# One megakernel on one core: four result buffers in the experts' stage, and a regrouped attention iteration with its correlation in two banks

**Profile.** One profiled execution on the slowest core, in us unless ns is written; L12 is line 12 of the kernel. 1 busy time (PEld: TensorE's weight loads), 2 busy tenths in 40 slices (PEclk: granted clock), 3 DMA queues, 4 the chain that ended last, 5 costly groups with the idle time before them and its releaser, 6 DMA issues.

```text
span 461.6 us, 8677 instructions
## 1 busy us (share of the span) xinstructions
PE 442.0 (96%) x2412; PEld 320.1 (69%) x2412; DVE 282.9 (61%) x920; ACT 229.8 (50%) x551; POOL 254.5 (55%) x328
## 2 busy tenths in 40 slices
PE   7899999999999999889999999999999999999997
PEld 3545455555555464444888889889899999888885
DVE  3678998898789776277823364443344444139875
ACT  4457777666667753752223336544555556322220
POOL 2455565565556535715677359888857500057770
PEclk9999999999999999999999999999999999999999
DMA  6246545544456220123996589889889652248983
GB/s 223 94 147 215 185 160 179 177 171 160 160 165 225 91 92 23 47 91 111 350 346 241 197 296 315 296 280 316 308 252 314 229 183 100 93 145 264 296 294 117
DMA packets 41452, 91.74 MB, mean 199 GB/s; under 512 B 5056, under 2 KB 5184, under 8 KB 41408
## 3 DMA queue, kind: packets, MB, share of 16 engines
q1 hardware_dynamic: 33984, 61.83, 39.0%
q0 software_dynamic: 7424, 29.37, 19.5%
HBM read 49.76 MB, written 41.42 MB: 198 GB/s over the span
## 4 chain that ended last, share of the span: by engine, by line
PE 57%; DVE 11%; DMA 11%; ACT 8%; issue 6%; POOL 6%; DVEq 0%; SPq 0%; ACTq 0%; POOLq 0%
PE bank L520 29%; DMA y_rows<-xg_sb 7%; PE bank L568 7%; POOL x_slots L1341 6%; PE bank L532 3%; ACT arena L860 3%; DVE bank L1055 3%; PE bank L744 3%; PE bank L646 2%; DVE arena L1014 2%; PE bank L644 2%; PE bank L540 2%; PE bank L667 2%; DMA x_slots<-spare,pos_i 2%; PE bank L578 2%
## 5 line engine op out<-in xcount | busy, mean ns | idle before, releaser
L520 PE MATMUL bank<-ring,xgT_hi 128*128 x376 | 69.5, 283 | 0.7 <-DVE xgT_lo L1123 0.7
L520 PEld LDWEIGHTS bank<-ring,xgT_hi 128*128 128x128 f32 x376 | 61.2, 190 | 4.9 <-issue 1.1
L520 PE MATMUL bank<-ring,xgT_lo 128*128 x188 | 53.2, 283 | 0.0
L1123 DVE TENSOR_TENSOR xgT_lo<-bank,xgT_hi 128x512 fp32r<-128x512 f32 x47 | 32.4, 691 | 30.1 <-ACT xgT_hi L922 27.0
L938 ACT COPY xg_sb<-bank 128x512 f32<-128x512 f32 x47 | 27.9, 593 | 29.6 <-DMA y_rows<-xg_sb 24.2
L1213 DVE TENSOR_TENSOR act_both<-bank,silu_sb 128x128 f32<-128x128 f32 x47 | 13.7, 291 | 43.4 <-ACT silu_sb L927 43.4
L1368 POOL DMA_INDIRECT x2T<-y_rows,pos_i x16 | 16.5, 1030 | 43.1 <-DMA y_rows<-xg_sb 38.5
L520 PE MATMUL bank<-tokens_hi,shgu_hi 128*128 128x512 f32 x96 | 37.5, 390 | 0.0
L520 PE MATMUL bank<-tokens_hi,shgu_lo 128*128 128x512 f32 x96 | 37.4, 389 | 0.0
L520 PE MATMUL bank<-x2T_lo,shgu_hi 128*128 128x512 f32 x96 | 37.3, 389 | 0.0
L568 PE MATMUL bank<-const_sb,arena 96*128 96x64 f32 x256 | 31.6, 277 | 4.6 <-DVE arena L1014 2.4
(11 more groups left out here) (180 smaller groups left out, 1133.8 us busy)
## 6 DMA issues: line engine op xcount, KB each, us to landing
x_slots<-x2T SPq DMA_DIRECT2D x47, 256.0 KB, 3.4
y_rows<-xg_sb SPq DMA_DIRECT2D x47, 256.0 KB, 3.3
x2T<-x_slots SPq DMA_DIRECT2D x39, 256.0 KB, 4.7
x2T<-w_experts POOLq DMA_DIRECT2D x8, 768.0 KB, 5.9
spare<-w_experts POOLq DMA_DIRECT2D x8, 768.0 KB, 7.0
resid<-x SPq DMA_DIRECT2D x16, 256.0 KB, 2.8
arena<-ctx SPq DMA_DIRECT2D x16, 256.0 KB, 3.0
x_rows<-arena SPq DMA_DIRECT2D x16, 256.0 KB, 2.0
```

Of the source, the lines that this page charges most:

```text
L520: last = mm(ps, a[i], b[k], start=start and n == 0, stop=stop and n == len(terms) - 1)
L1123: tt(dst, src, hi.bitcast(F32), ALU.subtract).then_inc(done, 1)
```

**Starting point.**

| what | value |
|---|---|
| time, median of 3 runs | 464.6 us (463.09 to 465.47) |
| profiled execution, its own time | 463.46 us |
| span of the profile | 461.6 us |
| TensorE (PE) busy | 442.0 us, 96% |
| VectorE (DVE) busy | 282.9 us, 61% |
| ScalarE (ACT) busy | 229.8 us, 50% |
| GpSimd (POOL) busy | 254.5 us, 55% |
| mean granted TensorE clock | 0.996 |

**Computes.**

```python
def reference(x, ctx, gate_w, w_gate_up, w_down, sh_gate_up, sh_down):   # x, ctx: (32, 64, 512) f32
    # attention by autocorrelation: 8 heads of 64 channels, 64 positions, topk = 8
    q, k = layernorm(x), ctx
    corr = ifft(fft(q) * conj(fft(k))).real          # along the 64 positions
    w, idx = top_k(corr, 8); w = softmax(w)
    out = sum_i w[i] * v[min(idx[i] + pos, 63)]      # v = ctx
    x = x + out
    # mixture of experts: 2048 tokens, hidden 512, 16 experts of 128, top 2, and a shared one of 512
    h = layernorm(x)
    shared = (silu(h @ Sg.T) * (h @ Su.T)) @ Sd.T
    routed = sum over the token's two experts of p_e * ((silu(h @ Ge.T) * (h @ Ue.T)) @ De.T)
    return x + shared + routed
```

**Change tried.** The results of the experts go round four buffers in place of two; the two new ones lie over constants that only the attention and the routing use, which are padded by 13 columns and reordered for it. In the attention:

- the correlation goes into halves of two banks, each with its own signal; maxima, exponentials, marks and mask are taken half by half,
- the "rest" product of the lags is no longer between the "first" products on TensorE but behind the spectrum of x, and goes into the bank of the transposes,
- the "rest" spectrum of the context goes, for pairs from 2 on, into the second bank of the lags' first products, once VectorE has read it,
- the router's products and the context's "first" products change places,
- VectorE's mean and variance (BATCH_NORM_AGGREGATE) stand apart from their BATCH_NORM_STATS2, with other work between them,
- GpSimd negates the maxima ahead of the root of pair n - 2.

```diff
-    ("minus_half", 1), ("eps", 1), ("minus_one", 1),
+    ("minus_half", 1), ("eps", 1), ("minus_one", 1), ("aligned", 13),
...
+YO = 4
         y_out = [xg_sb[:, i * D:(i + 1) * D] for i in range(2)]
+        y_out += [const_sb[:, SMALL + i * D:SMALL + (i + 1) * D] for i in range(2)]
...
-        ps_rest, ps_in0, ps_in1, ps_corr, ps_T, ps_w0, ps_w1, ps_out = bank
+        ps_corr1, ps_in0, ps_in1, ps_corr0, ps_T, ps_w0, ps_w1, ps_out = bank
+        ps_rest = ps_T
+        def ctx_rest_bank(p):
+            return ps_rest if p < 2 else ps_w[1]
+        def lags_of(k):
+            return ps_corr[k][:, 0:D // 2].rearrange("p (s l) -> p s l", l=L)
...
# TensorE
-                            at = c * P + s * L
-                            last = mm(ps_corr[:, at:at + L], products_in[s][0:EVEN, c * P:(c + 1) * P], C["corr"][0:EVEN, :],
+                            at = c % 2 * P + s * L
+                            last = mm(ps_corr[c // 2][:, at:at + L], products_in[s][0:EVEN, c * P:(c + 1) * P], C["corr"][0:EVEN, :],
                                       start=True, stop=True)
-                    last.then_inc(corr_psum, 1)
+                        if c % 2:
+                            last.then_inc(corr_psum, 1)
...
-                if live(n, 1):
-                    pe.wait_ge(ctx_lo_ready, n + 2)
-                    split_sequences(ps_in, matrices_halves, ctx_halves).then_inc(ctx_first_psum, 1)
                 if parts_at(n):
...
+                if live(n, 1):
+                    pe.wait_ge(ctx_lo_ready, n + 2)
+                    split_sequences(ps_in, matrices_halves, ctx_halves).then_inc(ctx_first_psum, 1)
                 if live(n, -1):
                     pe.wait_ge(lagwT_ready, n)
                     lag_sequences((0, 1), 0, True, False)
-                    wait(pe, ctx_rest_ready, min(n + 1, PAIRS))
-                    for k in range(2):
-                        mm(ps_rest[:, :], lag_matrices[k][:, P:2 * P], lag_halves[0], start=k == 0, stop=False, skip_group_check=True)
                     pe.wait_ge(lagwT_lo_ready, n)
                     lag_sequences((0,), 1, False, True).then_inc(w_first_psum, 1)
-                    mm(ps_rest[:, :], lag_matrices[0][:, P:2 * P], lag_halves[1], start=False, stop=True, skip_group_check=True).then_inc(w_rest_psum, 1)
                 if live(n, 1):
                     each_sequence(x_banks(n + 1), C["first"], xn, EVEN).then_inc(x_spectrum, 1)
-                    wait(pe, w_rest_ready, n)
-                    split_product(ps_rest[:, :], of_halves(matrices_halves, lambda w: w[:, P:2 * P]), ctx_halves,
+                if live(n, -1):
+                    for k in range(2):
+                        mm(ps_rest[:, :], lag_matrices[k][:, P:2 * P], lag_halves[0], start=k == 0, stop=False, skip_group_check=True)
+                    mm(ps_rest[:, :], lag_matrices[0][:, P:2 * P], lag_halves[1], start=False, stop=True, skip_group_check=True).then_inc(w_rest_psum, 1)
+                if live(n, 1):
+                    if n >= 1:
+                        pe.wait_ge(out_products_ready, n)
+                    split_product(ctx_rest_bank(n + 1)[:, :], of_halves(matrices_halves, lambda w: w[:, P:2 * P]), ctx_halves,
                                   True, True).then_inc(ctx_rest_psum, 1)
...
# VectorE
                 if live(n, 0):
-                    dve.wait_ge(corr_psum, n + 1)
-                    for s in range(SEGS):
-                        last = nc.vector.max(tops[:, s], lags[:, s])
-                    last.then_inc(maxima_ready, 1)
+                    maxima(n, 0)
+                if live(n, -2):
+                    mean_and_variance(1, n - 2)
+                if live(n, 0):
+                    maxima(n, 1)
...
                     tt(out_prod[0], ps_w[0][:, :], ctx_first[p % 3][0], ALU.mult)
+                if live(n, 2):
+                    mean_and_variance(0, n + 2)
+                if live(n, -1):
                     tt(out_prod[1], ps_w[1][:, :], ctx_first[p % 3][1], ALU.mult).then_inc(out_products_ready, 1)
...
-                    stt(lagw, ps_corr[:, :], TAKEN, expz, ALU.is_equal, ALU.mult).then_inc(masked, 1)
+                    for k in range(2):
+                        cols = slice(k * D // 2, (k + 1) * D // 2)
+                        dve.wait_ge(lags_marked, 2 * n + 1 + k)
+                        stt(lagw[:, cols], ps_corr[k][:, 0:D // 2], TAKEN, expz[:, cols], ALU.is_equal, ALU.mult).then_inc(masked, 1)
...
# GpSimd
-                if live(n, -2):
-                    root(1, n - 2)
                 if live(n, 0):
...
+                if live(n, -2):
+                    root(1, n - 2)
...
# ScalarE, the experts' results
-                wait(act, y_stored[j % 2], 16 * (j // 2))
-                copy(y_out[j % 2], ps_y[j % 2][:, :]).then_inc(y_ready, 1)
+                wait(act, y_stored[j % YO], 16 * (j // YO))
+                copy(y_out[j % YO], ps_y[j % 2][:, :]).then_inc(y_ready, 1)
```

More of the change, by code:

```diff
@@ L122 @@
 CONSTANTS = [
-    ("minus_half", 1), ("eps", 1), ("minus_one", 1),
+    ("minus_half", 1), ("eps", 1), ("minus_one", 1), ("aligned", 13),
     ("first", P), ("rest", P), ("context", 2 * P),
-    ("corr", L), ("out_first", L), ("out_rest", P),
-    ("identity", P), ("earlier", P), ("ones", P), ("count", P), ("tile_edge", E),
+    ("corr", L), ("out_first", L), ("out_rest", P), ("earlier", P), ("ones", P),
+    ("identity", P), ("count", P), ("tile_edge", E),
     ("router", E),
 ]
-EARLY = 3 + 4 * P
+SMALL = 16
+EARLY = SMALL + 4 * P
 def constants():
@@ L140, in constants @@
         "router": (p[:, None] % GW == np.arange(E)[None, :]), "minus_half": np.full((P, 1), -0.5), "eps": np.full((P, 1), EPS),
-        "minus_one": np.full((P, 1), -1.0),
+        "minus_one": np.full((P, 1), -1.0), "aligned": np.zeros((P, 13)),
     }
@@ L183, in build @@
             at += width
-        lag_columns = const_sb[:, 3:3 + 2 * P]
+        lag_columns = const_sb[:, SMALL:SMALL + 2 * P]
         resid = sb("resid", [P, PAIRS * D])
@@ L259, in build @@
         y_out = [xg_sb[:, i * D:(i + 1) * D] for i in range(2)]
+        y_out += [const_sb[:, SMALL + i * D:SMALL + (i + 1) * D] for i in range(2)]
+        assert SMALL + 2 * D == sum(w for n, w in CONSTANTS[:[n for n, _ in CONSTANTS].index("identity")]) and len(y_out) == YO
         xgT_halves = [[half[:, i * D:(i + 1) * D] for half in (xgT_hi, xgT_lo)] for i in range(2)]
@@ L322, in build @@
         bank = [stack.enter_context(nc.psum_tensor(f"bank{i}", [P, D], F32)) for i in range(8)]
-        ps_rest, ps_in0, ps_in1, ps_corr, ps_T, ps_w0, ps_w1, ps_out = bank
-        ps_in, ps_w = (ps_in0, ps_in1), (ps_w0, ps_w1)
+        ps_corr1, ps_in0, ps_in1, ps_corr0, ps_T, ps_w0, ps_w1, ps_out = bank
+        ps_in, ps_w, ps_corr = (ps_in0, ps_in1), (ps_w0, ps_w1), (ps_corr0, ps_corr1)
+        ps_rest = ps_T
         def x_banks(p):
             return ps_w if p < 2 else ps_in
+        def ctx_rest_bank(p):
+            return ps_rest if p < 2 else ps_w[1]
+        def lags_of(k):
+            return ps_corr[k][:, 0:D // 2].rearrange("p (s l) -> p s l", l=L)
         ps_xgT, ps_gu, ps_y, ps_actT = bank[1:3], bank[6:8], bank[3:5], bank[5]
@@ L380, in build @@
         y_ready = sem("y_ready")
-        y_stored = [sem("y_stored0"), sem("y_stored1")]
+        y_stored = [sem(f"y_stored{i}") for i in range(YO)]
         y_gathered = [sem(f"y_gathered{i}") for i in range(YTILES)]
@@ L495, in store_y @@
                 sp.wait_ge(y_ready, j + 1)
-                sp.dma_start(y_rows[j * P:(j + 1) * P, :], y_out[j % 2]).then_inc(y_stored[j % 2], 16)
+                sp.dma_start(y_rows[j * P:(j + 1) * P, :], y_out[j % YO]).then_inc(y_stored[j % YO], 16)
             all_scattered(sp)
@@ L563, in iteration @@
                     pe.wait_ge(products_ready, n + 1)
-                    wait(pe, masked, n)
+                    wait(pe, masked, 2 * n)
                     for c in range(KB):
                         for s in range(2):
-                            at = c * P + s * L
-                            last = mm(ps_corr[:, at:at + L], products_in[s][0:EVEN, c * P:(c + 1) * P], C["corr"][0:EVEN, :],
+                            at = c % 2 * P + s * L
+                            last = mm(ps_corr[c // 2][:, at:at + L], products_in[s][0:EVEN, c * P:(c + 1) * P], C["corr"][0:EVEN, :],
                                       start=True, stop=True)
-                    last.then_inc(corr_psum, 1)
+                        if c % 2:
+                            last.then_inc(corr_psum, 1)
                 if n == PAIRS:
@@ L575, in iteration @@
                     wait(pe, x2T_ready, n - 2)
+                    if n == 1:
+                        pe.wait_ge(ctx_rest_ready, 2)
                     for c in range(KB):
@@ L584, in iteration @@
                     shared_half(0, 1, 0, range(2, 3))
-                if live(n, 1):
-                    pe.wait_ge(ctx_lo_ready, n + 2)
```

(74 more changed lines are left out.)

**Predicted.** VectorE and TensorE were taken to share the attention's limit, TensorE to pace the experts. Gains of 0.5 (plain iterations), 2 (router) and 1.5 us (experts) made 4 us, less a little for start and end: 461.0 us, range 456.5 to 465.0.

**Outcome.** Run time went down by 1.4%.

The changed kernel takes 457.16 us (median of 4 runs, 457.01 to 457.51) where the kernel before took 463.85 us in the same series: 6.7 us less, ratio 0.9855 with a 95% interval of 0.9814 to 0.9895.

What follows compares the result with a forecast made beforehand.

Steps and rivals of the forecast that it cites:

- the sum: Whole kernel: 0.5 us from plain iterations, 2 us from router ones, 1.5 us from the experts, 4 us in all.
- The term of the experts, 1.5 us: Experts' stage: TensorE sets the pace and waits 2.4 us in all; four buffers remove most of that, 1.5 us.
- A plain iteration gains 0 to 0.1 us: Attention iterations without router work: TensorE returns to the next correlation as before; ten iterations gain 0.5 us together.
- the 10.2 us it started from: Attention: time of a plain iteration from correlation to correlation, against 11.1 us for one with router work.
- the strongest way to the other side: Attention's last output product waits for GpSimd, 0.4 us in each of sixteen iterations, experts give nothing: 467 us or more; slower by over 0.5%: 0.10.
- The new bank removes that wait: Plain attention iteration: the context's rest product no longer awaits ScalarE's copy of the lags' rest through a shared bank.
- A router iteration gains 0.3 us: Attention iterations with router work: two rest products, 0.66 us, leave the chain, less 0.3 us given back; six times, 2 us.
- gains 0.4 us at the correlation: Plain attention iteration: VectorE gains 0.4 us at the correlation, then waits for the transposed lags all the same.
- VectorE is busy some 9.5 us: Attention: VectorE's busy time in each iteration, plain or router, taken as limiting what reordering can win.
- The bound of some 0.7 us: Attention: no reordering can win much over 0.7 us an iteration, because of VectorE's busy time.
- A little: Start and end of the kernel: an unsized deduction from the 4 us gain, leading to 461 us.
- the 2.5 of the sum: Attention's share of the forecast gain: 0.5 us from plain iterations plus 2 us from router ones.

**Why the prediction was right on direction and range, and short on the experts.**

The forecast was 461.0 us, in a range of 456.5 to 465.0; 457.16 us came, 6.7 us less than before, where the sum had 4 us or less. The main cause is the experts' stage: with four result buffers ScalarE no longer waits for the stores, and TensorE gets through the 47 tiles in 121.93 us in place of 125.96, 4.0 us less. With the four buffers and the attention untouched the kernel took 459.86 us against 463.68 us. The attention comes second: its iterations are 3.4 us shorter in all where the granted clock stays at 1.00 (from VectorE's first RECIPROCAL to its last 154.49 us with the changed attention and three buffers, against 157.89 us with the old one and only the context's bank moved, which left the iterations as they were). With the attention's part alone the kernel took 461.63 us against 463.68 us, but its runs had the lower clocks; at equal mean clocks it was some 3 to 5 us faster than the kernel before. Some 0.9 us goes back at the end.

- **The term of the experts, 1.5 us, was mis-sized: 4.0 us.** The step was that TensorE sets the pace in the stage and waits only 2.4 us in all. The mechanism was right: ScalarE no longer waits the 24.2 us for stores, and of that only a small part had reached TensorE. But TensorE's waits as the trace names them were taken for its loss. One stall of 2.22 us in ScalarE is booked as 0.21 us of waiting on TensorE and put off its next tile by 0.4 us. Between the first and the last SiLU, TensorE stood idle for 1.8 us before and 0.05 us after, and its busy time for the same 911 records of products fell from 124.13 to 121.88 us: more than half of the loss was booked as busy time. The Trainium skill, page "Perfetto Trace Analysis", section "Identifying the Most-Contended Engine", says that the busy share of matmuls is no good measure of how near TensorE is to its limit, because pipelined instructions look smaller in the trace. The trace agrees that the share misleads: it was 98.5% in the stage before, and the pace still had 3.2% to give.
- **That the stores' return was the cause is shown.** With three buffers the tiles take 121.89 us, with four 121.93, with two 126.19, the attention being the changed one in all three.
- **A plain iteration gains 0 to 0.1 us: right for most, 0.11 us** (10.04 to 9.93), though the 10.2 us it started from was read at the one plain iteration that is longer than the others. There the time from correlation to correlation fell from 10.19 to 9.94 us. Directly behind two router iterations a plain one became 0.08 to 0.10 us longer. The reason given for TensorE was right: the lags' rest product comes late, and its copy, GpSimd's product and the last output product still follow. What the prediction named as the strongest way to the other side, the last output product waiting for GpSimd, is in the trace too, at 0.3 us an iteration; it did not make the iteration longer, since the old chain had been longer still. With the rest products put ahead of the spectrum of x the iteration falls to 9.44 us and the kernel to 450.20 us.
- **"The new bank removes that wait", said of the chain of a plain iteration: true of the wait, and without worth by itself.** With that bank alone the kernel took 464.26 us against 463.04 us (ratio 0.9986 to 1.0042), and a plain iteration 10.04 us as before. I had read one chain through ScalarE's exponentials to its copy of the lags' rest, and a second one of nearly equal length led from the same exponentials to VectorE's marks.
- **A router iteration gains 0.3 us: right, 0.40 and 0.23 us** in the two kinds. The two rest products that stood between the lags' first products did hold VectorE: with them moved directly behind, and the bank, router iterations fall from 11.13 to 10.27 us and the kernel to 457.99 us against 463.57 us. The change keeps less of that. It also puts the router's products ahead of the context's first products, which lengthens the chain through ScalarE's copy of the latter; that this is what costs it the difference follows from the two chains, and was not run by itself.
- **VectorE "gains 0.4 us at the correlation": it is worth nothing.** In the changed kernel it waits as long for the last output product instead (0.44 us before, 0.41 us after). With its old order put back the kernel took 455.96 us, no more than the change, and the plain iteration stayed at 9.93 us.
- **"VectorE is busy some 9.5 us" of each iteration, as the floor: misread.** In the kernel before it was busy for 8.98 us of a plain iteration of 10.04 us and for 8.94 us of a router one of 11.13 us. The bound of some 0.7 us held, but not by VectorE: the shortest plain iteration of any of these kernels is 9.44 us, and there it is TensorE that is busy all of the time, VectorE 8.9 us of it.
- **"A little" taken off for start and end: wrong in sign at the start.** The first two iterations are 1.6 us shorter in the trace. In both traces a stretch at the lower clock fell into the first of them (granted clock 0.83 from 20 to 30 us). In traces in which it did not, they took 8.93 and 10.04 us with the old iteration and 8.23 and 9.59 us with the new one, so 1.1 us is a gain of the change. From the third iteration on the attention gained 2.4 us, next to the 2.5 of the sum. At the end 0.9 us went back, as VectorE waited 2.5 us for a gather and TensorE 1.1 us for VectorE. That price goes with the buffers: from the last SiLU to the last addition the kernels with two took 62.24 to 62.27 us, those with three or four 62.60 to 63.30 us.

**What to carry to other kernels.**

Size a stall of a feeding engine by the pace of the engine that it feeds: take the time from the start of one instruction to its next start in every tile, and sum up what the stalled tiles have over the regular ones. The named waits gave 2.4 us where the pace gave 4.0.

When a bank or a buffer is freed, look for a second chain of the same length from the same instruction before giving the first one a price, and look at what the freed order pushes late: here one bank was worth nothing alone and 5.6 us with three products moved behind the ones that VectorE awaits, and the place of those three products decided 7 us in the changed kernel.

Before two kernels are compared by a difference of 1%, look at the granted clock of their runs, and at where it fell in the two traces. Here the lower clock hid part of what the attention brought: 2.0 us by the medians, 3.4 us by its iterations.

**What the runs showed of the hardware.**

Runs of one and the same kernel scatter by 4 to 6 us, and the time goes in part with TensorE's mean granted clock. With the experts' buffers alone the runs with a mean clock of 0.999 or 1.000 took 457.24, 457.52 and 457.69 us, those with 0.989 or less 461.35, 461.43 and 461.85 us; one with 0.995 took 461.33 us, so the clock is not all of it. In the trace of the kernel with the bank and the rest products directly behind, the granted clock is below 1.00 in one 10 us stretch of the first forty; that stretch and the one before it:

```profile
0.00:10.00 10.00, 8.68 (x21) 3.71 (x21) 3.42 (x7) 4.40 (x7) 3.08 (x13) 1.00 0.75 243
10.00:20.00 10.00, 7.94 (x35) 4.56 (x34) 6.74 (x34) 6.39 (x17) 2.79 (x7) 0.83 0.37 120
```

A mean of 0.83 is a third of the 10 us at 1.2 GHz and the rest at 2.4 GHz, behind a stretch in which TensorE was busy 8.68 us of 10. The kernel with VectorE's old order had no such stretch in its profile; its span of 452.4 us is shorter than the changed kernel's 455.3 us although from the first RECIPROCAL to the last it took 154.55 us, as long as the change with three buffers (154.49 us). Such stretches also come late: with the buffers alone the granted clock was 0.68 from 170 to 180 us, behind 10 us in which TensorE was busy 9.80 us. The Trainium skill, page "TensorE: Matmul & The Clock Gate", section "What's actually happening", says that the number of products run at the lower clock at a kernel's start varies from run to run of one kernel. The traces agree that it differs from run to run, as to where it falls too: from 10 to 20 us in most of them, from 20 to 30 us in the kernel before, in both stretches in the changed one, in neither with VectorE's old order. The length of a plain iteration at full clock repeats to 0.03 us, and shows differences that the times of the kernels do not.
